# Line matmuls of the large maps split into three strips of TensorE's columns

## The edit

Each of the three line matmuls is written as three: output rows (columns of the weights) 0 to 31, 32 to 63 and 64 to 87, each with its own slice of the weights and the same moving data. All else stays.

```diff
                 for k in range(3):
-                    mm = pe.matmul(line_bank[:, k, :], up[:, k, :], gram[:, :] if k < 2 else one[:, :, NMEM], start=True, stop=True)
+                    for a in range(0, WL, 32):
+                        b = min(a + 32, WL)
+                        mm = pe.matmul(line_bank[a:b, k, :], up[:, k, a:b], gram[:, :] if k < 2 else one[:, :, NMEM], start=True, stop=True)
                 mm.then_inc(lined, 1)
```

## The program it belongs to

```python
te = te / jnp.sqrt(jnp.einsum('bij,bij->bj', te, te))[:, None, :]
tr = tr / jnp.sqrt(jnp.einsum('bij,bij->bj', tr, tr))[:, None, :]
sim = jnp.einsum('bij,bik->bjk', te, tr)
sim = sim.reshape(nseq, p2, nmem, p2).transpose(2, 0, 1, 3)
p = jax.nn.softmax(softmax_temp * sim, axis=3)
pmt_down = jnp.einsum('mnij,mnj->mni', p, labels_down).reshape(nmem, nseq, wf, hf)
pmt = _bilinear(pmt_down, (wl, hl))
mean = jnp.mean(pmt, axis=0, keepdims=True)
std = jnp.std(pmt, axis=0, ddof=1, keepdims=True)
certainty = jnp.exp(ALPHA / (1.0 + std ** 2) - ALPHA)
return certainty * mean + test_scores
```

## Baseline

| | before |
|---|---|
| time, median of three | 2748.98 us |
| profiled execution: time | 2748.28 us |
| profiled execution: span | 2746.1 us |
| TensorE matmuls busy | 2673.6 us, 97% |
| TensorE weight loads busy | 2204.8 us, 80% |
| VectorE busy | 2130.8 us, 78% |
| ScalarE busy | 2114.9 us, 77% |
| GpSimd busy | 1894.6 us, 69% |

### One profiled run, no edit

One profiled execution on the slowest core, in us unless ns is written; L12 is line 12 of the kernel. 1 busy time (PEld: TensorE's weight loads), 2 busy tenths in 40 slices (PEclk: granted clock), 3 DMA queues, 4 the chain that ended last, 5 costly groups with the idle time before them and its releaser, 6 DMA issues.

```text
span 2746.1 us, 59786 instructions
## 1 busy us (share of the span) xinstructions
PE 2673.6 (97%) x15694; PEld 2204.8 (80%) x15694; DVE 2130.8 (78%) x5412; ACT 2114.9 (77%) x4905; POOL 1894.6 (69%) x1252
## 2 busy tenths in 40 slices
PE   2999999999999999999999999999999999999996
PEld 2888888888888888888888888888888888888885
DVE  3777787878877788777777878787778877887785
ACT  4777777777777777777777777777777777777775
POOL 6676766767667676776767667676676767667675
PEclk9999999999999999999999999999999999999998
DMA  7766667676666766667666766666667676676764
GB/s 237 194 190 189 179 190 204 184 197 182 187 184 184 193 194 195 194 188 198 190 192 175 196 196 188 193 184 184 184 182 203 193 192 190 181 210 187 192 175 129
DMA packets 246165, 520.35 MB, mean 189 GB/s; under 512 B 40872, under 2 KB 175888, under 8 KB 245753
## 3 DMA queue, kind: packets, MB, share of 16 engines
q1 hardware_dynamic: 245753, 515.80, 67.5%
HBM read 512.18 MB, written 3.52 MB: 188 GB/s over the span
## 4 chain that ended last, share of the span: by engine, by line
PE 97%; DMA 1%; issue 1%; POOL 1%; SPq 0%; DVE 0%; POOLq 0%; ACT 0%; DVEq 0%; ACTq 0%
PE banks L753 92%; PE banks L736 4%; DMA labd<-lab_down 1%; DMA raw_all<-L_conv_train_labels 0%; PE banks L765 0%; POOL tsc_all L482 0%; DMA rkb<-rkd 0%; SPq L224 0%; POOL te_lo L493 0%; POOL prods L499 0%; POOL terms L512 0%; DVE lo_all L612 0%; SPq L233 0%; DVE gram L665 0%; DVE lab_rows L625 0%
## 5 line engine op out<-in xcount | busy, mean ns | idle before, releaser
L636 DVE CUSTOM_DVE_ANT_0 banks<-banks,labb 121x484 f32<-121x484 f32 x1920 | 1269.7, 668 | 547.8 <-ACT banks L389 542.0
L389 ACT ACTIVATE banks<-banks 121x484 f32<-121x484 f32 x1920 | 1077.9, 561 | 579.0 <-PE banks L753 576.3
L753 PE MATMUL banks<-hi_all,te_hi 128*121 128x484 f32 x3840 | 1472.3, 383 | 23.7 <-POOL te_lo L493 23.6
L753 PE MATMUL banks<-lo_all,te_hi 128*121 128x484 f32 x3840 | 1465.9, 382 | 0.0
L476 POOL TENSOR_TENSOR sumsq<-sq_all 128x484 f32<-128x484 f32 x496 | 611.6, 1233 | 813.5 <-DVE lo_all L612 796.1
L753 PE MATMUL banks<-hi_all,te_lo 128*121 128x484 f32 x3840 | 1154.6, 382 | 0.0
L482 POOL TENSOR_TENSOR tsc_all<-raw_all,rkb 128x968 f32<-128x968 f32 x484 | 1106.8, 2287 | 10.5 <-DMA rkb<-rkd 10.5
L753 PEld LDWEIGHTS banks<-hi_all,te_hi 128*121 128x121 f32 x3840 | 700.3, 182 | 177.7 <-issue 37.9
L753 PEld LDWEIGHTS banks<-hi_all,te_lo 128*121 128x121 f32 x3840 | 699.8, 182 | 143.1
L753 PEld LDWEIGHTS banks<-lo_all,te_hi 128*121 128x121 f32 x3840 | 699.8, 182 | 140.3
L612 DVE TENSOR_TENSOR lo_all<-tsc_all,hi_all 128x968 fp32r<-128x968 f32 x482 | 630.9, 1309 | 2.1 <-ACT hi_all L377 2.0
(11 more groups left out here) (54 smaller groups left out, 482.2 us busy)
## 6 DMA issues: line engine op xcount, KB each, us to landing
raw_all<-L_conv_train_feats SPq DMA_DIRECT2D x500, 484.0 KB, 7.2
rkb<-rkd SPq DMA_DIRECT2D x485, 242.0 KB, 6.9
labb<-labd SPq DMA_DIRECT2D x482, 228.8 KB
te_both<-L_conv_test_feat SPq DMA_DIRECT2D x17, 484.0 KB, 8.3
te_both<-L_conv_train_labels SPq DMA_DIRECT2D x32, 226.9 KB, 3.7
rkd<-rk_rows SPq DMA_DIRECT2D x260, 2.8 KB
te_rkb<-rkd SPq DMA_DIRECT2D x17, 242.0 KB, 5.7
one<-quotd SPq DMA_DIRECT2D x68, 58.6 KB
```

What stands on the lines that cost most here:

```text
L389: act.activation(bank, bank, ACT.Exp, accum_out=column(den, par, s, t)).then_inc(exped, 1)
L636: dve.tensor_tensor_reduce(out=s_bank[(s * JT + t) % BANKS], in0=s_bank[(s * JT + t) % BANKS], in1=labb[s % LAB][:, :], scale=1.0, scalar=0.0,
L753: mm = pe.matmul(s_bank[(s * JT + t) % BANKS], te_part(te, par, c, t), part[:, c, :], start=(k == 0), stop=(k == 5))
```

## Timing with the edit

The kernel needs nearly the same time, 0.21% less.

The kernel after takes 2743.84 us, the median of 14 runs (2742.86 to 2744.77); the kernel before, run beside it, takes 2749.35 us (2748.30 to 2751.03). The ratio is 0.9979 with a 95% interval of 0.9971 to 0.9988: 5.5 us less, a small gain clear of noise. The profiled executions' spans went from 2746.1 to 2741.6 us, 4.5 us apart.

A forecast was written before the change was run, and what follows sets the result against it. The prediction took TensorE to bound the kernel; 0 to +0.18 us a line block made 0 to 3 us over sixteen. It forecast 2749.5 us, no measurable change, range 2747 to 2753 us.

The forecast's parts named there:

- TensorE sets the end and the line block lies on it: TensorE is 97% of the last chain; line matmuls between norm block and next scores count fully, once per 16 sequences.
- a narrow record costs 28.5 ns, as in the norm block: Line block: 18 narrow records at the norm's 28.5 ns each make 0.51 us, against 0.49 for six whole records.
- three strips load the same 88 columns and so cost the same as one whole load: Line weight loads: the cost per column seems to be kept, so three strips cost as one wide load.
- my dearer case: Line strips: each waits for its own previous load, 112 ns per three; 37 ns a record, 0.67 us a block.
- the step from narrow to wide tiles only moves behind the lines: TensorE stream: the tile-width step, paid before between norm and lines, moves behind the lines; no size of its own given.
- the block can't gain more than its 0.49 us, 7.8 us in all: Line blocks: 0.49 us each, about 7.8 us for sixteen, 0.28% of the kernel, cap any gain.
- The other side: Line strips of one k don't overlap: 18 records at 82 ns, 1.48 us a block, about 2765 us; slower's chance 0.08.

## Review

### Why the prediction was wrong

I had forecast 2749.5 us and no measurable change; the kernel got 5.5 us faster. The main cause: the short line matmuls now run side by side in three strips of the array's columns, directly behind a norm block that already runs in strips. Their 18 records go from first to last start in 163 ns, where six whole records took 413; and the way in from the norm block fell from 197 to 84 ns, the way out rose from 78 to 143. With the same 18 records put into one strip, the time was 2750.7 us against 2743.8, and they took 545 ns.

- **That TensorE sets the end and the line block lies on it: right.** 97% of the chain is TensorE before and after, and the blocks' shortening, 0.279 us x 16, shows in the time. That the seventeenth block, behind the loop, is another matter was said but not priced: in the tail it gave 0.5 us more.
- **That a narrow record costs 28.5 ns, as in the norm block: wrong, and this is the step that failed.** I divided the norm's time by its 48 records, matched it with the 32 columns of a weight load and concluded that the loads set the price and the moving side adds nothing. Eighteen at that price made 0.51 us a block. The lines' narrow records cost 163 / 17 = 9.6 ns each. Records go in rounds, one for each strip. In the norm a round of four takes 103 ns, 26 ns a record, and it is set by the 121 moving columns: with 121 moving columns in the lines, the weights being the same, a round of three took 103 ns too, and the kernel 2752.4 us. The 1.37 us that I divided held 1.18 from the norm's first start to its last, and 0.20 of way out, which I spread over its records. With 22 moving columns a round of three took 31 ns, and there the columns of the weights do set it: 31 ns in the strips with 32 of them, 25 in the one with 24. So the price I took belonged to the norm's moving columns and not to narrow loads.
- **That three strips load the same 88 columns and so cost the same as one whole load: right within one strip, wrong across strips.** In one single strip, records of 32, 32 and 24 weight columns took about 32, 32 and 25 ns, 88 together, against 78 for a whole one. But loads of different strips ran at the same time: the 18 loads started within 0.23 us in three strips and within 0.61 in one. That a strip would wait 112 ns for its own load, my dearer case, fell too: a load is that long in the trace, but even in one single strip a record took 32 ns.
- **That the step from narrow to wide tiles only moves behind the lines: wrong in size.** From the norm's last record to the lines' first it was 197 ns and became 84, as the strips joined the norm's own rounds; behind the lines it rose from 78 to 143 ns, less than the 197 in front before. The net is 48 ns a block saved.
- **That the block can't gain more than its 0.49 us, 7.8 us in all: right as a bound, for the loop**, and it should have warned me that 0.2% was within reach.
- **The other side, strips that don't overlap, 2765 us:** with all in one strip they took 32 ns a record, not the 82 of a whole one with 88 weight columns, and the kernel 2750.7 us.

The Trainium skill, "TensorEngine Tiling (Array Packing)", Key Properties, says that tiles are independent and may load weights and multiply in parallel, and that changing the tiling mode drains the engine. The trace agrees with the first: a round of three strips takes 31 ns, where a single strip took 32 for one record. For the second it shows a price at the change of width, and not the drain itself: strips between two wide score matmuls enter 91 ns late and leave 64 ns later than whole matmuls. Set there, away from the norm block, the strips' block took 638 ns and the whole lines' 639, and the kernel, 2749.4 us, was no faster than before. So the gain needs both, the strips and the narrow neighbour whose step it shares.

### What to carry to other kernels

When small matmuls stand next to a stretch that runs in column strips, put them into strips too: here they overlapped and joined that stretch at its own pace, 84 ns behind it instead of 197. The same strips between wide matmuls may gain nothing, as the steps in and out eat the overlap. Don't price a narrow matmul by the mean of another one: look for the round, leave the block's way out aside, and ask what sets the round's length. In the norm it was the 121 moving columns (103 ns); in the lines, with 22, it was the columns of the weights (31 ns for 32, 25 for 24).

### What the runs showed of the hardware

The strips don't keep the program's order among themselves. The last line record in program order, which carries the semaphore for all, started 17 to 20 ns ahead of another strip's last record in each of the 16 blocks of the loop, and 60 ns ahead in the tail; by the modelled ends it was done 11 to 15 ns earlier, and 73 in the tail. It belongs to the strip with 24 weight columns, whose records came every 25 ns where the other strips' came every 31. With 121 moving columns, where all three strips kept the same pace of 103 ns, no other strip's record started later than this one in the loop.

The increment was not early, though. In each of the 16 blocks of the loop it came some 40 ns after the latest modelled end of all 18 records, and in the tail as well, where its own record had ended 113 ns before (all by the modelled ends). The tail in the kernel after (start us, us, what): the records end at 2734.20 us, the increment comes at 2734.24, where the chain of waits leaves TensorE, and ScalarE's copy of the result follows 0.02 us later.

```profile
2733.68 0.41 PE L767 MATMUL banks<-gram,up 110*32 110x22 f32 x12 [17.10 <-DVE gram L665]
2733.87 0.33 PE L767 MATMUL banks<-one,up 110*24 110x22 f32 x6
```

```profile
2734.24 0.02 issue
2734.26 0.22 ACT lines L409
```

The Trainium skill, "TensorE: Matmul & The Clock Gate", The mechanism, says that matmuls start and end strictly in program order, so that one increment on the last is enough. This trace shows the starts otherwise, and the measurement decides as to them. That one increment is enough the trace bears out, by the ends that it models.
